# Preparing rotary attention: products placed between the groups of transposes, and key copies on GpSimd

## The diff under test

The two copies of the key stack move from VectorE to GpSimd: VectorE signals `rstack_ready` after the last of its own six products of a stack, GpSimd then copies and signals `rkeys_ready`, and TensorE waits for that ahead of the third group of transposes (the first of the keys). On TensorE, the product for `r` of the next tile is issued after the second group of transposes of a tile. After the third group come a third of the next chunk's q, k, v products (first three tiles of a chunk) or the next-but-one chunk's input transposes (last tile). The normalized input runs one chunk further ahead on VectorE, TensorE and ScalarE, and VectorE's bias sums for q, k and v move behind the last stack of a chunk.

```diff
--- before.py
+++ after.py
@@ -423,6 +423,7 @@
         r_psum = sem("r_psum")
         r_taken = sem("r_taken")
         rstack_ready = sem("rstack_ready")
+        rkeys_ready = sem("rkeys_ready")
         rT_psum = sem("rT_psum")
         rT_act = sem("rT_act")
         first_psum = sem("first_psum")
@@ -566,8 +567,13 @@
 
 
 
+            for n in range(NT):
+                rq, rk = rot_q[:, n % 2, :, :], rot_k[:, n % 2, :, :]
+                pool.wait_ge(rstack_ready, n + 1)
+                pool.tensor_copy(rk[:, :, 0:3 * RD].rearrange("p h (a w) -> p h a w", a=3)[:, :, 0:3:2, :],
+                                 rq[:, :, 0:2 * RD].rearrange("p h (a w) -> p h a w", a=2))
+                pool.tensor_copy(rk[:, :, RD:2 * RD], rq[:, :, 2 * RD:3 * RD]).then_inc(rkeys_ready, 1)
             pool.wait_ge(v_ready, 3 * NC)
-            pool.wait_ge(rstack_ready, NT)
             pool.memset(vgrp, 0.0).then_inc(os_clear, 1)
             pool.wait_ge(os_clear, 2)
             for g in range(HG):
@@ -1012,44 +1018,47 @@
                 pe.wait_ge(r_taken, c * TPC + (t + 1))
                 pe.matmul(ps[5 + t % 2], rot_xnT[c % 2][:, t * P:(t + 1) * P], r_wr[:, :], start=True, stop=True).then_inc(r_psum, 1)
 
-            def rot_qkv(c):
-                transposed(6, c)
-                if c > 0:
-                    pe.wait_ge(v_ready, 2 * NC + c)
-                for t in range(TPC):
-                    for j in range(3):
-                        mm = pe.matmul(ps[2 + j][:, t * P:(t + 1) * P], rot_xnT[c % 2][:, t * P:(t + 1) * P],
-                                       r_wqkv[:, j * D:(j + 1) * D], start=True, stop=True)
-                mm.then_inc(qkv_psum, 1)
+            def rot_qkv(c, third):
+                if c == NC:
+                    return
+                if third == 0:
+                    transposed(6, c)
+                    if c > 0:
+                        pe.wait_ge(v_ready, 2 * NC + c)
+                for n in range(TPC * third, TPC * third + TPC):
+                    t, j = divmod(n, 3)
+                    mm = pe.matmul(ps[2 + j][:, t * P:(t + 1) * P], rot_xnT[c % 2][:, t * P:(t + 1) * P],
+                                   r_wqkv[:, j * D:(j + 1) * D], start=True, stop=True)
+                if third == 2:
+                    mm.then_inc(qkv_psum, 1)
 
             def rot_transposes(c, t):
                 pe.wait_ge(rstack_ready, c * TPC + (t + 1))
                 for v in range(4):
                     pe.wait_ge(rT_act, c * (4 * TPC) + (4 * t + v + 1))
+                    if v == 2:
+                        pe.wait_ge(rkeys_ready, c * TPC + (t + 1))
                     stack = (rot_q, rot_k)[v // 2]
                     for h in range(8):
                         mm = pe.transpose(ps[(1, 7)[v % 2]].bitcast(F16)[:, h * P:(h + 1) * P], stack[:, t % 2, 8 * (v % 2) + h, :],
                                           ident16[:, :])
                     mm.then_inc(rT_psum, 1)
+                    if v == 1 and c * TPC + t + 1 < NT:
+                        rotary((c * TPC + t + 1) // TPC, (t + 1) % TPC)
+                    if v == 2:
+                        if t < TPC - 1:
+                            rot_qkv(c + 1, t)
+                        elif c + 2 < NC:
+                            front(6, c + 2)
 
             front(6, 0)
-            rot_qkv(0)
+            for third in range(3):
+                rot_qkv(0, third)
             rotary(0, 0)
+            front(6, 1)
             for c in range(NC):
-                more = c + 1 < NC
-                rotary(c, 1)
-                rot_transposes(c, 0)
-                if more:
-                    front(6, c + 1)
-                rotary(c, 2)
-                rot_transposes(c, 1)
-                if more:
-                    rot_qkv(c + 1)
-                rotary(c, 3)
-                rot_transposes(c, 2)
-                if more:
-                    rotary(c + 1, 0)
-                rot_transposes(c, 3)
+                for t in range(TPC):
+                    rot_transposes(c, t)
             pe.sem_inc(xT_psum, 1)
             pe.wait_ge(rT_act, 4 * NT + 2)
 
@@ -1322,13 +1331,13 @@
                     act.wait_ge(rT_psum, c * (4 * TPC) + (4 * t + v + 1 + 8))
                     act.activation((RQ, RK)[v // 2][:, 8 * (v % 2):8 * (v % 2) + 8, c * CT + t * P:c * CT + (t + 1) * P],
                                    ps[(1, 7)[v % 2]].bitcast(F16).rearrange("p (h t) -> p h t", h=8), ACT.Copy).then_inc(rT_act, 1)
+                    if t == TPC - 1 and v == 2 and c + 2 < NC:
+                        rot_front(c + 2)
 
             rot_front(0)
+            rot_front(1)
             for c in range(NC):
-                rot_copies(c, 0)
-                if c + 1 < NC:
-                    rot_front(c + 1)
-                for t in range(1, TPC):
+                for t in range(TPC):
                     rot_copies(c, t)
             act.sem_inc(xT_ready, 1)
 
@@ -1951,24 +1960,22 @@
                 steps.mark(dve.scalar_tensor_tensor(rq[:, :, 2 * R:3 * R], r3, S_ROT, rq[:, :, 0:R], ALU.mult, ALU.subtract))
                 steps.mark(dve.scalar_tensor_tensor(rq[:, :, Q0 + 2 * DH:Q0 + 3 * DH], q3, S_ROT, rq[:, :, Q0:Q0 + DH],
                                                     ALU.mult, ALU.subtract))
-                dve.tensor_copy(rk[:, :, 0:3 * R].rearrange("p h (a w) -> p h a w", a=3)[:, :, 0:3:2, :],
-                                rq[:, :, 0:2 * R].rearrange("p h (a w) -> p h a w", a=2))
-                steps.done(dve.scalar_tensor_tensor(rk[:, :, Q0 + DH:Q0 + 2 * DH], k3, S_ROT, rk[:, :, Q0:Q0 + DH],
-                                                    ALU.mult, ALU.subtract))
-                dve.tensor_copy(rk[:, :, R:2 * R], rq[:, :, 2 * R:3 * R]).then_inc(rstack_ready, 1)
+                dve.scalar_tensor_tensor(rk[:, :, Q0 + DH:Q0 + 2 * DH], k3, S_ROT, rk[:, :, Q0:Q0 + DH],
+                                         ALU.mult, ALU.subtract).then_inc(rstack_ready, 1)
+                steps.wait()
+                dve.wait_ge(rstack_ready, c * TPC + t + 1)
 
             front(6, 0)
+            front(6, 1)
             rot_take(0)
             for c in range(NC):
-                more = c + 1 < NC
-                rot_stack(c, 0)
-                if more:
-                    front(6, c + 1)
-                rot_stack(c, 1)
-                rot_stack(c, 2)
-                if more:
+                for t in range(TPC - 1):
+                    rot_stack(c, t)
+                if c + 2 < NC:
+                    front(6, c + 2)
+                rot_stack(c, TPC - 1)
+                if c + 1 < NC:
                     rot_take(c + 1)
-                rot_stack(c, 3)
             dve.sem_inc(xn_ready, 1)
 
             turn = 0
```

## The program it belongs to

```python
q = (x @ Wq + bq).reshape(B, S, H, Dh)
k = (x @ Wk + bk).reshape(B, S, H, Dh)
v = (x @ Wv + bv).reshape(B, S, H, Dh)
r = (x @ Wr + br).reshape(B, S, H, Dr)
q = jnp.concatenate([q, r], axis=-1)
k = jnp.concatenate([k, r], axis=-1)
scores = jnp.einsum('bqhd,bkhd->bhqk', q * scale, k)
attn = jax.nn.softmax(scores, axis=-1)
out = jnp.einsum('bhqk,bkhd->bqhd', attn, v).reshape(B, S, H * Dh)
return out @ Wo + bo
```

## Where the time went without the edit

| | |
|---|---|
| Time before, median of 3 runs | 2182.89 us (2182.58 to 2184.97) |
| Time of the profiled execution | 2184.48 us |
| Span of the profiled execution | 2182.4 us |
| Busy over the span: PE, DVE, ACT, POOL | 1797.6, 1335.2, 1341.1, 33.7 us |
| 1160 to 1180 us (one chunk): PE, DVE, ACT busy | 15.35, 16.73, 15.45 us |
| Granted TensorE clock, 1150 to 1160 us, and after that to 1232 us | 0.83, 1.00 |
| ScalarE's copies of transposed groups (L1323) | 64, mean 1029 ns |

### Profiler output for the unedited kernel

How to read it: one execution, slowest core, us unless ns; L and a number is a source line. 1 busy time by engine, 2 the same in 40 slices (tenths; PEclk the granted TensorE clock), 3 DMA queues, 4 the chain that set the end, 5 groups by cost and what they waited for, 6 DMA issues and landing times.

```text
span 2182.4 us, 32588 instructions
## 1 busy us (share of the span) xinstructions
PE 1797.6 (82%) x12810; PEld 784.7 (36%) x12810; DVE 1335.2 (61%) x2790; ACT 1341.1 (61%) x1330; POOL 33.7 (2%) x82
## 2 busy tenths in 40 slices
PE   5867588888888785783977689999999999998388
PEld 4545411111111364552655323333333333332356
DVE  5585700000000465667878888888888888882687
ACT  1013599999999542221756536666666666667266
POOL 2000000000000000110000000000000000000000
PEclk9979799999999896895999879999999999999589
DMA  1000000000000000000000000000000000000100
GB/s 51 1 15 0 0 1 1 1 1 1 1 1 1 6 0 0 1 30 10 1 6 1 1 1 1 1 1 1 1 1 1 1 1 1 1 1 1 39 1 20
DMA packets 10524, 11.10 MB, mean 5 GB/s; under 512 B 1984, under 2 KB 8480, under 8 KB 10400
## 3 DMA queue, kind: packets, MB, share of 16 engines
q1 hardware_dynamic: 10400, 9.36, 1.5%
HBM read 8.25 MB, written 1.05 MB: 4 GB/s over the span
## 4 chain that ended last, share of the span: by engine, by line
PE 54%; ACT 19%; DVE 15%; issue 10%; DMA 0%; DVEq 0%; ACTq 0%; SPq 0%
ACT BIG L1234 14%; PE banks L1113 11%; PE banks L1067 11%; PE banks L1094 10%; PE banks L992 3%; PE banks L976 2%; DVE BIG L1822 2%; PE banks L636 2%; PE banks L826 2%; DVE W4K L2011 2%; PE banks L587 1%; ACT BIG L1323 1%; PE banks L911 1%; PE banks L915 1%; PE banks L801 1%
## 5 line engine op out<-in xcount | busy, mean ns | idle before, releaser
L1349 ACT ACTIVATE probs<-banks 128x1024 f32<-128x1024 f32 x512 | 496.3, 1021 | 265.5 <-PE banks L1094 265.1
L1995 DVE TENSOR_REDUCE W4K<-banks 128x1 f32<-128x512 f32 x944 | 590.3, 684 | 80.7 <-PE banks L1067 76.9
L1234 ACT ACTIVATE BIG<-banks 128x1536 f32<-128x1536 f32 x342 | 459.2, 1591 | 1.4 <-PE banks L664 1.2
L1067 PE MATMUL banks<-BIG 128*128 128x512 f16 x1024 | 352.1, 393 | 14.3 <-DVE W4K L2011 11.7
L1094 PE MATMUL banks<-BIG 128*128 128x512 f16 x1024 | 305.0, 381 | 3.7 <-DVE W4K L2020 2.5
L676 PE MATMUL banks<-BIG 128*32 128x512 f32 x2048 | 274.5, 608 | 6.0 <-DVE W4K L1663 5.6
L1113 PE MATMUL banks<-probs,W4K 128*32 128x512 f32 x2048 | 272.8, 605 | 0.4 <-ACT probs L1349 0.4
L1067 PEld LDWEIGHTS banks<-BIG 128*128 128x128 f16 x1024 | 80.9, 99 | 297.2 <-DVE W4K L1995 210.8
L664 PE MATMUL banks<-BIG 32*128 32x512 f16 x1024 | 134.2, 386 | 61.8 <-ACT BIG L1234 61.8
L1663 DVE COPY W4K<-banks 128x512 f32<-128x512 f32 x16 | 11.1, 692 | 268.0 <-PE banks L676 268.0
L1094 PEld LDWEIGHTS banks<-BIG 128*128 128x128 f16 x1024 | 97.5, 98 | 130.0 <-ACT probs L1349 22.2
(11 more groups left out here) (334 smaller groups left out, 1951.0 us busy)
## 6 DMA issues: line engine op xcount, KB each, us to landing
BIG<-in_m_w SPq DMA_DIRECT2D x2, 1024.0 KB, 5.5
BIG<-W4K SPq DMA_DIRECT2D x64, 1.0 KB
out<-X SPq DMA_DIRECT2D x1, 1024.0 KB, 5.1
a_proj<-in_a_proj SPq DMA_DIRECT2D x16, 1.0 KB
BIG<-in_f_B SPq DMA_DIRECT2D x1, 256.0 KB, 2.9
BIG<-in_f_A SPq DMA_DIRECT2D x1, 256.0 KB, 3.1
a_proj<-in_r_wr SPq DMA_DIRECT2D x1, 256.0 KB, 2.8
W4K<-in_r_br SPq DMA_DIRECT2D x1, 256.0 KB, 3.0
```

The source lines that it names most:

```text
L1067: return pe.matmul(bank, RQ[:, head, tile * P:(tile + 1) * P], RK[:, head, c * CT:(c + 1) * CT], start=True, stop=True)
L1234: act.activation(cprobs[:, m % CRING:m % CRING + w, :], banks[:, m % (2 * CW):m % (2 * CW) + w, :], ACT.Exp, scale=1.0 / (S_COS * S_COS * ...
L1349: act.activation(probs[:, kt % 2, 2 * half:2 * half + 2, :], banks[:, 2 * half:2 * half + 2, :], ACT.Exp, scale=1.0 / (S_ROT * S_ROT * (DH ...
L1995: dve.tensor_reduce(mxp[:, n // MCH % 2, n % MCH:n % MCH + 1], bank, AX, ALU.max).then_inc(ring_taken, 1)
```

## A guess before measuring

It took a ring of VectorE, TensorE and ScalarE to bound the stage. Fifteen steps +2.6 us, the first stack 0.65 earlier and the lower clock about +1 summed to +2.9: 2185.8 us, range 2182.0 to 2190.5.

## On the chip

The kernel needs nearly the same time, 0.45% more.

The changed kernel takes 2193.93 us (median, 2191.61 to 2195.86) against 2183.98 us for the kernel before in the same comparison: a ratio of 1.0045, 95% interval 1.0032 to 1.0058. It is slower by about 10 us.

A forecast was written before the change was run, and what follows sets the result against it.

The forecast's parts named there:

- the chain: In each stage step, transposes, product for r, stack and handover run serially: 5.03 us against 4.86, +2.6 us over fifteen steps.
- the product up to the bias sum: Within a step, the product for r on TensorE up to VectorE's start was put at 1.12 us.
- The stack: VectorE's work in a step, from bias sum to last product, would take 2.96 us instead of 3.6.
- a low clock: At the first stack, its transposes and the product behind them meet the lower clock: about +1 us, an estimate.
- the first stack's transposes: At the stage's start, 16 transposes would take 1.72 us at the lower clock against 1.08.
- the sum: All predicted differences for the whole kernel together: +2.9 us, giving 2185.8 us.
- the mean step: Kernel before, first to sixteenth stack's transposes: 15 steps in 72.83 us, 4.86 us a step, compared with 5.03.
- the strongest danger: In the stage, fp16 GpSimd copies take twice the estimate, delaying third group and banks: 0.4 us more per step, 2192 us.
- GpSimd's copies: Per stack, GpSimd's 1,536 values should take some 1.9 us, with about half a microsecond of slack left.

## Afterwards

### Why the prediction was wrong

**The main cause.** The change put the product for r behind two groups of transposes of the tile ahead of it. Each step then became a chain: transposes of stack n, product n+1, VectorE's stack n+1, transposes of stack n+1. In the last chunk, where no other work filled TensorE's idle time, its granted clock fell from 1.00 to a mean of 0.72 to 0.78 and stretched the chain's two TensorE pieces: the two groups of transposes from 0.90 to 1.59 us, the product up to the bias sum from 1.22 to 2.16. The last three steps took 20.08 us against 12.39 before, which is 7.7 of the 10 us lost: 4.7 of them the clock, 3.0 the chain. With only that product put back ahead of the transposes the kernel took 2179.68 us instead of 2193.93, a ratio to the kernel before of 0.9977 (0.9968 to 0.9987).

**Right: the chain, as a mechanism.** The prediction said that a step would become serial and take 5.03 us, although VectorE's stack got shorter, for +2.6 us over 15 steps. At the full clock the steps took 5.02 to 5.22 us, mostly 5.12, and the chain cost some 3.8 us: 0.6 in the first step, 0.3 in the next eleven, 3.0 in the last three. The stack was nearly as predicted (2.96), 2.95 us from the bias sum to the end of the last product. The product up to the bias sum was 1.22 us in most steps instead of the 1.12 taken from the trace before; what lengthens it was not tested. It makes about 1 us in all. With the two copies put back on VectorE a step at the full clock became 5.69 us and the kernel took 2205.98 us.

**Wrong: the clock.** The prediction charged a low clock about 1 us, at the first stack only, and reckoned every later step at the full clock, at which the kernel before ran them. That term was mis-sized, and it decides the miss: about 1 us was charged, and some 6.5 came. The charge itself was about right in size: the first step took 6.05 us, 0.93 more than a step at the full clock, all of it in the product for r (2.01 us instead of 1.08); the first stack's transposes, which the prediction had at 1.72 us, took 1.10. Left out were 4.7 us in the last three steps and 0.9 at the first score products, eight of which took 3.60 us instead of 1.90.

The prediction looked at the chain's length and not at what the chain does to TensorE's idle time: in the tile before the fall TensorE had its 32 transposes and one product for r, and then waited 1.76 us for VectorE. With 32 matmuls that nobody reads added in that tile and in the last chunk, the clock stayed at 1.00 through the three steps, and they took 15.37 us instead of 20.08: 4.7 us of their excess of 7.7 is the clock. That kernel took 2187.09 us (2185.30 to 2190.08), near the 2185.8 predicted. That does not confirm the sum, since its first score products still met the low clock.

The Trainium skill, "TensorE: Matmul & The Clock Gate", Part 1, says that a gate passes half or all of the clock's pulses by how busy the engine has been. The trace agrees: the granted clock of the changed kernel was 1.00 from 1200 to 1212 us and 0.50 from 1242 to 1248, the levels of 2.4 and 1.2 GHz, and 16 transposes took 1.07 us ahead of the fall and 1.80 at it.

**A coarse reading: the mean step.** The prediction compared its chain with a mean of 4.86 us a step. That mean hides unlike steps: three of 7.8 us with a chunk's q, k, v products in them, and the others of 3.5 to 4.6, those of the last chunk at 4.0 to 4.4. Steps 2 to 12 came out even (56.16 against 55.88 us): what the three long steps gained, the others lost. The last chunk had no long step to gain from, and it is there that the chain cost 3 us and then the clock. The mean gave 2.6 us for the chain where 3.8 came, and hid where TensorE would go idle.

**Wrong: the strongest danger.** The prediction saw the way to a clear slowdown in GpSimd's copies. They took 1.04 and 0.62 us, 1.66 together against an estimate of 1.9, and TensorE waited for them in no step of the changed kernel's profile. Where the product for r keeps its lead, TensorE does wait for them: 5.7 us in the stage with the copies alone moved into the kernel before. Yet that kernel took 2180.25 us, ratio 0.9981 (0.9971 to 0.9990). The changed kernel's 2193.93 us is near the 2192 at which that danger was priced, by coincidence: the cause is another.

**What stays open.** Why the product for r takes 0.1 us longer up to the bias sum. And when just the clock falls: with the copies back on VectorE, TensorE waited 2.37 us at the same place of two chunks, and the transposes behind the wait took 1.89 us in one and 1.07 in the other.

### What to carry to other kernels

When work in an in-order queue moves, follow the ring that it closes: work issued ahead of a wait is a lead that lets two engines overlap, and behind the wait the same work makes them take turns, so that what is saved on one engine is only subtracted from a longer sum. Then ask, for every part of the loop and the last chunk above all, what TensorE still has to do while it waits; where nothing fills the wait the clock can fall and stretch the chain just where it is bare. A mean over unlike steps doesn't show that: price each kind by itself.

### What was not expected of the hardware

Unread products made a kernel faster: 32 added matmuls brought the changed kernel from 2193.93 us (ratio to the kernel before 1.0045) to 2187.09 (1.0021), by keeping the granted clock at 1.00 through the last three steps. The clock had fallen although TensorE's longest wait in the two tiles ahead of it was 1.76 us.

Copies on GpSimd slow some instructions of VectorE beside them, and are slowed by them. In the changed kernel four normalizations of the input took 1.12 us with GpSimd idle and 2.15 us beside its copies (the timeline's lines):

```profile
1143.94 1.12 DVE L1399 TENSOR_SCALAR xn<-X,mean,rstd 128x128 f32<-128x128 f32 x4 [1.27 <-PE banks L593]
...
1165.71 2.15 DVE L1399 TENSOR_SCALAR xn<-X,mean,rstd 128x128 f32<-128x128 f32 x4
```

It cost nothing there, since VectorE had the product for r to wait for anyway. With the copies alone moved into the kernel before, the 512-value copy took 1.07 us instead of 0.61 where it met a fresh stack, and a 256-value scaling on VectorE 0.69 instead of 0.28. The Trainium skill, "SBUF — State Buffer", section "Who interferes with whom", says that the two engines share a pair of ports, and that a VectorE instruction in a two-port mode, which tensor_scalar can enter, and one on GpSimd shut each other out for a whole instruction. VectorE's durations here, all of tensor_scalar, agree with that (the four normalizations lost 1.03 us, the first copy takes 1.04); no run here isolates the port or shows the mode.
